# Expert mixture in tiles of 256 rows, with the first layer's weights held in the array and split once per tile

## The chip, the core and the metric

The kernel runs on one core of a Trainium2 chip. The metric is device time in microseconds of one execution; smaller is better. The engines are named TensorE (PE; its weight loads are PEld), VectorE (DVE), ScalarE (ACT), GpSimd (POOL) and SyncE (SP); a name with a q behind it is the engine's sequencer, which loads registers, waits on semaphores and issues DMAs.

## The reference

4096 rows (4 sequences of 1024) of 256 floats go through a windowed attention block and then through a mixture of 8 experts, of which each row uses 2:

```
x = x + layernorm(attention(layernorm(x)))
# mixture, on xn = layernorm(x):
raw  = softmax(xn @ gate)                       # [rows, 8]
g    = raw kept at its two largest, divided by their sum
h_e  = relu(xn @ W1[e] + b1[e])                 # 256 -> 512, for each expert e
y_e  = h_e @ W2[e] + b2[e]                      # 512 -> 256
x = x + layernorm(sum over e of g[e] * y_e)
```

Everything is float32.

## The kernel before

**Stages.** The kernel has four parts in time. A short start loads the input and the small weights. The attention stage runs over 16 steps of two row groups, all engines in an order written out by hand (`run_steps`, L44: each stage function has a lag, and at every step all stages run once in the listed order). Beside it the gate logits are made, each row's two experts are picked, and GpSimd scatters the normed rows into lists by expert in DRAM (`rows_in`, `send` L794, the indirect DMA at L797). Then comes the expert stage, then an end stage that weighs the two results of each row, norms, adds and stores.

**Lists and tiles.** Each expert has a list of up to 4096 rows and one tile more. Counts depend on the data, so the number of tiles is fixed at the worst case: TILES = 4096*2/128 + 7 = 71 tiles of 128 rows (L86). VectorE works out at run time which expert and which first row each tile has and writes them to `jobs` (L1180 to L1209). Lists are closed with blocks of filler rows (`end_lists`, L367), and tiles beyond the last list read spare filler blocks (L723).

**The expert stage.** A product of float32 quality is made from float32r operands: a value is split into a high part (rounded to float32r) and a low part (the rest), and three products are summed: high*low, high*high, low*high. For a tile, SyncE loads 128 rows (`load_rows`, L403). TensorE transposes them (`turn_rows`, two 128-wide transposes), ScalarE copies the result to the high part `xgh`, VectorE subtracts to get `xgl`. The first layer (`hidden`, L624) has the rows as the stationary operand and the weights as the moving one: a bias product and six products of 512 columns. ScalarE applies relu (`hr`), TensorE transposes the hidden rows (`turn_hidden`, four transposes), ScalarE and VectorE split them into `hTh` and `hTl`. The second layer (`outp`, L638) is a bias product and twelve products of 256 columns. VectorE copies the output (`copy_out`) and works out where the rows go (`number`), GpSimd scatters them (`scatter_back`, L549). TensorE's order at each step is: transposes of tile j, transposes of the hidden rows of tile j-2, first layer of tile j-1, second layer of tile j-2. The expert number of a tile comes to TensorE by register, five tiles packed into one load (`load_code`, L595).

**Weights.** SyncE loads both layers' weights of all experts during attention into memory that attention has finished with (`load_w`, L375). The first layer's are split beside attention: ScalarE makes `w1h` in `stage_rows` (L1339), GpSimd `w1l` in `low1` (L671), VectorE the last two pieces. The second layer's are split at the end of attention: ScalarE makes `w2h` in `high2` (L1374), VectorE `w2l` in `low2` (L1119), in two lots. `split_bias` (L1122) splits both layers' biases into three bf16 parts.

Of the kernel before, what the change touches and what calls it, by code (L numbers as in the profile page):

```python
# [28 lines left out]
P = 128  # L29
# [41 lines left out]
def build(nc, x, wqkvT, woT, bo, cw1, cb1, cw2, cb2, cw3, cb3, gate, w1, b1, w2, b2, consts, out):  # L71
# [13 lines left out]
    ROOM = N + P  # L85
    TILES = N * TOPK // P + E - 1  # L86
    SPARE = (E - 1) * P
# [15 lines left out]
    rows_back = nc.dram_tensor("rows_back", [TOPK * N + (TILES + 1) * P, D], F32, kind="Internal").ap()  # L103

    with ExitStack() as top:
# [19 lines left out]
        jobs = sb(top, "jobs", [1, 3, TILES], I32)  # L125
        mark = sb(top, "mark", [P, TILES])
        past = sb(top, "past", [P, TILES])
        tails = sb(top, "tails", [1, E], I32)
        fill = sb(top, "fill", [P, RW])
# [131 lines left out]
        lend = [V[:, :], NT * D + F + D]  # L261
        gw = carve(P, 5, NT)
        cnt = carve(P, 6, E)
        at = NT * D + (F + D + E * P) // 2
# [5 lines left out]
        ebase = con[:, P * 2 + E:P * 2 + 2 * E]  # L270
# [9 lines left out]
        s_wlast = sem("last_expert_weights_loaded1")  # L280
        s_wraw = [sem(f"expert_weights_loaded{n}") for n in range(2)]
        s_whi = [sem(f"weights_high{n}") for n in range(2)]
        s_wlo = [sem(f"weights_low{n}") for n in range(2)]
# [9 lines left out]
        s_hTp = sem("hidden_transposed")  # L293
# [15 lines left out]
        w1h = sb(ctx, "w1h", [P, E * EW], F32R)  # L309
        sb(ctx, "gap_q", [P, NT * RW - E * EW])  # L310
        alias = ExitStack()
        halo = 2 * PAD * D
        w1r = sb(alias, "w1r", [P, E * EW])
        sb(alias, "gap_kr", [P, halo])
        w2r = sb(alias, "w2r", [P, E * EW])
        alias.close()
        w1l = sb(ctx, "w1l", [P, E * EW], F32R)
        bias = sb(ctx, "bias", [P, F + D], BF16)
        sel = sb(ctx, "sel", [P, E * P], BF16)
        used = (F + D + E * P) // 2  # L320
        sb(ctx, "gap_k", [P, halo - used])
        alias = ExitStack()
        sb(alias, "skip_v", [P, E * EW])
        braw = sb(alias, "braw", [3 * E, F + D])
# [3 lines left out]
        w2h = sb(ctx, "w2h", [P, E * EW], F32R)  # L328
        xg = sb(ctx, "xg", [P, 4, RW])
        xoff = sb(ctx, "xoff", [P, 3])  # L330
        xid = sb(ctx, "xid", [P, 4], I32)
        xgh = sb(ctx, "xgh", [P, 2, KC, P], F32R)
        xgl = sb(ctx, "xgl", [P, 2, KC, P], F32R)
        ysb = sb(ctx, "ysb", [P, 4, D])
        hr = sb(ctx, "hr", [P, 2, F])
        hTh = sb(ctx, "hTh", [P, 2, FC, P], F32R)
        hTl = sb(ctx, "hTl", [P, 2, FC, P], F32R)
# [17 lines left out]
        parts = ((w1v, w1r, w1h, w1l), (w2v, w2r, w2h, w2l))  # L355
# [10 lines left out]

        def end_lists(eng, tail, lo, hi):  # L367

            for e in range(lo, hi):
                first = eng.value_load(tails[0:1, e:e + 1], min_val=0, max_val=E * ROOM - P)  # L370
                eng.dma_start(rows_in[ds(first, P), :], fill[:, :]).then_inc(tail, 16)

        def stage4_sp(sp):

            def load_w(e, part):  # L375
                if part == 0:

                    apart(sp, (s_prod, G * e + G), (s_wraw[0], 16 * e))
                else:
                    apart(sp, (s_wvp, G * e + G), (s_wvd, G * e + G))  # L380
                src, raw_w = parts[part][0:2]
                sp.dma_start(raw_w[:, ds(e * EW, EW)].rearrange("p (e c f) -> p e c f", e=1,
                                                                c=src.shape[2]),
                             src[:, ds(e, 1)]).then_inc(s_wlast if isinstance(e, int) and
                                                        e + part == E else s_wraw[part], 16)
# [5 lines left out]
            for n in range(3):  # L391
                r = slice(n * E, (n + 1) * E)
                sp.dma_start(braw[r, 0:F], b1).then_inc(s_braw, 16)
                sp.dma_start(braw[r, F:F + D], b2).then_inc(s_braw, 16)
# [8 lines left out]
            def load_rows(j, k):  # L403
# [3 lines left out]
                                      max_val=E * ROOM + SPARE - P)  # L407
                sp.dma_start(xg[:, k, :], rows_in[ds(first, P), :]).then_inc(s_xg[k], 16)
# [3 lines left out]
            for k in range(4):  # L412
                sp.wait_ge(s_yst[k], 16 * ((TILES + 3 - k) // 4))
# [15 lines left out]
        def stage4_act(act):  # L429
            def rows_high(j, k):  # L430
                act.wait_ge(s_xgp, j + 1)
                need(act, s_h, j - 1)
                k = k % 2
                nc.scalar.copy(xgh[:, k, :, :], psT[k][:, 0:D].rearrange("p (c m) -> p c m", c=KC)) \  # L434
                  .then_inc(s_xgh, 1)

            def hidden_high(j, k):
                act.wait_ge(s_hTp, j + 1)
                need(act, s_y, j - 1)
                k = k % 2  # L440
                nc.scalar.copy(hTh[:, k, :, :], psB[k][:, :].rearrange("p (c m) -> p c m", c=FC)) \  # L441
                  .then_inc(s_hTh, 1)

            def relu(j, k):
                act.wait_ge(s_h, j + 1)
                need(act, s_hTp, j - 1)
                k = k % 2
                nc.scalar.activation(hr[:, k, :], psA[k][:, 0:F], ACT.Relu).then_inc(s_hr, 1)  # L448

            run_steps(act, TILES, [(0, rows_high), (2, hidden_high), (1, relu)], 4)  # L450
# [26 lines left out]
        def stage4_dve(v, weights_of):  # L477
# [5 lines left out]
            def rows_low(j, k):  # L483
                v.wait_ge(s_xgh, j + 1)
                k2 = k % 2
                nc.vector.tensor_tensor(xgl[:, k2, :, :].rearrange("p c m -> p (c m)"), psT[k2][:, 0:D],  # L486
                                        xgh[:, k2, :, :].bitcast(F32).rearrange("p c m -> p (c m)"),
                                        ALU.subtract).then_inc(s_xgl, 1)

            def number(j, k):  # L490
# [4 lines left out]
                w = xg[:, k, D + 1:D + 2]  # L495
# [1062 lines left out]
```

## Time and profile before

| what | value |
|---|---|
| time, median of 3 runs | 770.91 us (769.98 to 771.27) |
| the profiled execution's own time | 769.45 us |
| its span, first to last instruction | 767.6 us |
| mean granted TensorE clock | 0.860 of full speed |
| PE, PEld busy | 588.6 us (77%), 507.5 us (66%) |
| DVE, ACT, POOL busy | 538.3 us (70%), 283.9 us (37%), 360.2 us (47%) |

Busy time is an average over stages with different limits, so it is read by stretch. The span begins with the start stage (to about 44 us), attention and routing go to about 434 us, the expert stage to about 715 us, and the end stage to 767.6 us. The 1.6 to 2 us between span and time lie around the program.

### The profile page before, as it was taken

Reading aid. Unit: us, or ns where it says so; the run is one execution under the profiler, and the core shown is the slowest. Engines: PE = TensorE matmul, PEld = TensorE weight load, DVE = VectorE, ACT = ScalarE, POOL = GpSimd, SP = SyncE. Lnnn points to the kernel's source line nnn. Section 1 sums busy time; section 2 is a strip of 40 time slices with the busy share of each in tenths; the row PEclk is TensorE's granted clock in tenths of the full one; section 3 lists DMA queues with packets and bytes.
Section 4 is the critical chain, followed back from the end, with each engine's and each line's share of the span. In section 5 each row is a group of like instructions: output and inputs, shape, how many; then the busy total and the mean of one; then the engine's idle time right before and its main releaser. Section 6 shows DMA issues by size and latency. Waiting matters only on the chain.

```text
span 767.6 us, 14224 instructions
## 1 busy us (share of the span) xinstructions
PE 588.6 (77%) x3575; PEld 507.5 (66%) x3611; DVE 538.3 (70%) x1239; ACT 283.9 (37%) x553; POOL 360.2 (47%) x370
## 2 busy tenths in 40 slices
PE   6978978888879845776740399999999999999200
PEld 3866878778768744665630288888888888888100
DVE  7569999999899878989758254444444444444395
ACT  2542234334343312113344034444434343443284
POOL 2204555547776767777787312222222222222296
PEclk9998999999897967777665599999999999999655
DMA  8141001001111020111114212222222222221583
GB/s 301 36 96 36 28 29 28 28 28 56 56 46 43 23 82 28 56 56 55 57 59 128 73 50 70 69 69 69 69 69 69 69 69 69 69 67 50 216 326 137
DMA packets 32105, 58.16 MB, mean 76 GB/s; under 512 B 5709, under 2 KB 21224, under 8 KB 31552
## 3 DMA queue, kind: packets, MB, share of 16 engines
q1 hardware_dynamic: 24288, 38.87, 15.5%
q0 software_dynamic: 6480, 17.77, 6.5%
q10 hardware_dynamic: 1296, 1.05, 0.5%
q8 instruction: 17, 0.28, 0.1%
q14 instruction: 24, 0.20, 0.1%
HBM read 32.21 MB, written 23.94 MB: 73 GB/s over the span
## 4 chain that ended last, share of the span: by engine, by line
PE 36%; issue 19%; POOL 18%; DVE 14%; DMA 1%; ACT 1%; DVEq 1%; POOLq 0%; SPq 0%; ACTq 0%
POOL rows_in L797 6%; PE psA L616 5%; PE psA L620 4%; PE psC L616 4%; PE psA L617 4%; PE psC L620 4%; PE psC L617 4%; PE psB L683 4%; POOL wval L662 4%; DVE raw L945 3%; PE psT L683 3%; POOL ln_var L757 2%; DVE wval L662 2%; DVE prod L933 1%; PE psC L612 1%
## 5 line engine op out<-in xcount | busy, mean ns | idle before, releaser
L551 POOL DMA_INDIRECT rows_back<-ysb,xid x71 | 68.1, 959 | 219.2 <-DVE xid L505 208.2
L1447 PE MATMUL psC<-con,wval 128*128 128x128 f32 x896 | 114.5, 293 | 8.0 <-POOL wval L662 7.3
L1447 PEld LDWEIGHTS psC<-con,wval 128*128 128x128 f32 x896 | 112.8, 209 | 8.5 <-issue 8.5
L486 DVE TENSOR_TENSOR xgl<-psT,xgh 128x256 fp32r<-128x256 f32 x71 | 30.1, 424 | 116.8 <-ACT xgh L434 116.7
L662 POOL TENSOR_TENSOR wval<-fw,V 128x1536 f32<-128x1536 f32 x32 | 95.5, 3004 | 17.0 <-DVE fw L985 13.8
L933 DVE TENSOR_TENSOR prod<-Q,K 128x1792 f32<-128x1792 f32 (+1 forms) x32 | 84.0, 2630 | 0.2
L616 PE MATMUL psC<-w2l,hTh 128*128 x284 | 76.2, 302 | 0.0
L448 ACT ACTIVATE hr<-psA 128x512 f32<-128x512 f32 x71 | 42.5, 599 | 75.3 <-PE psA L620 75.3
L617 PE MATMUL psC<-w2h,hTh 128*128 x284 | 70.0, 280 | 0.0
L616 PE MATMUL psA<-w1l,xgh 128*128 x142 | 69.5, 489 | 0.5 <-issue 0.5
L797 POOL DMA_INDIRECT rows_in<-xr,slots x56 | 58.1, 1037 | 20.8 <-issue 18.7
L434 ACT CAST xgh<-psT 128x256 fp32r<-128x256 f32 x71 | 26.5, 373 | 102.4 <-PE psT L683 102.4
L511 DVE TENSOR_TENSOR hTl<-psB,hTh 128x512 fp32r<-128x512 f32 x71 | 49.1, 691 | 19.8 <-ACT hTh L441 19.8
L945 DVE TENSOR_REDUCE raw<-prod 128x112 f32<-128x1792 f32 x32 | 62.9, 2006 | 0.0
L662 DVE TENSOR_TENSOR wval<-fw,V 128x256 f32<-128x256 f32 x32 | 59.0, 1885 | 3.1 <-DVE fw L985 1.7
L617 PE MATMUL psA<-w1h,xgh 128*128 x142 | 56.6, 398 | 0.0
L616 PEld LDWEIGHTS psC<-w2l,hTh 128*128 128x128 f32 x284 | 54.4, 192 | 0.2 <-issue 0.2
L1419 PE MATMUL psA<-wqkv,early 128*128 128x256 f32 x208 | 53.7, 416 | 0.0
L617 PEld LDWEIGHTS psC<-w2h,hTh 128*128 128x128 f32 x284 | 53.6, 189 | 0.0
L757 POOL TENSOR_TENSOR ln_var<-ln_moments,con 128x2 f32<-128x2 f32 x32 | 30.6, 957 | 48.4 <-DVE ln_moments L1009 48.3
L1460 PE MATMUL psB<-wo,attT 128*128 128x256 f32 x128 | 50.7, 566 | 0.0
L683 PE MATMUL psT<-con,xg 128*128 128x128 f32 x142 | 28.7, 285 | 27.7 <-DMA xg<-rows_in 26.8
(198 smaller groups left out, 1251.3 us busy)
## 6 DMA issues: line engine op xcount, KB each, us to landing
xg<-rows_in SPq DMA_DIRECT2D x71, 129.0 KB, 2.1
yp<-rows_back SPq DMA_DIRECT2D x16, 512.0 KB, 9.8
xs<-in_x SPq DMA_DIRECT2D x4, 1024.0 KB, 11.5
w1r<-in_w SPq DMA_DIRECT2D x8, 512.0 KB, 3.6
w2r<-in_w SPq DMA_DIRECT2D x8, 512.0 KB, 3.9
out_x<-fin SPq DMA_DIRECT2D x8, 512.0 KB, 2.6
rows_in<-fill SPq DMA_DIRECT2D x11, 129.0 KB, 3.1
rows_back<-ysb,xid POOLq DMA_INDIRECT x71, 2.5
```

The costliest lines, as they stand in the source:

```text
L551: nc.gpsimd.indirect_dma_start(rows_back, bass.IndirectOffsetOnAxis(ap=xid[:, k:k + 1], axis=0), ysb[:, k, :], None).then_inc(s_yst[k], 16)
L616: nc.tensor.matmul(bank, xh[:, c, :], wl[:, w], start=False, stop=False)
L617: nc.tensor.matmul(bank, xh[:, c, :], wh[:, w], start=False, stop=False)
L620: mm = nc.tensor.matmul(bank, xl[:, c, :], wh[:, ds(e * EW + c * n, n)], start=False, stop=(c == chunks - 1))
L662: return on.tensor_tensor(wval[:, c, lo * D:hi * D].rearrange("p (a d) -> p a d", d=DH), fw[:, c, lo * H:hi * H].rearrange("p (a o) -> p a ...
L683: mm = nc.tensor.transpose(dst[:, c * P:(c + 1) * P], src[:, c * P:(c + 1) * P], ident)
L797: nc.gpsimd.indirect_dma_start(rows_in, bass.IndirectOffsetOnAxis(ap=slots[:, g, n, i:i + 1], axis=0), rows[:, i, :], None).then_inc(s_sca ...
L933: nc.vector.tensor_tensor(prod[:, c, :].rearrange("p (w d) -> p w d", w=WIN), Q[:, ds(u * C + c, 1), 0:D] .to_broadcast([P, WIN, D]), K[:, ...
L945: nc.vector.tensor_reduce(raw[:, c, :], prod[:, c, :].rearrange("p (a d) -> p a d", d=DH), AX.X, ALU.add).then_inc(s_raw, 1)
L1419: mm = nc.tensor.matmul(bank[:, c * D:(c + 1) * D], lhsT[:, c, i, :], wqkv[:, i, n * D:(n + 1) * D], start=(i == 0), stop=(i == KC - 1))
L1447: mm = nc.tensor.matmul(psW[:, (i * C + c) * P:(i * C + c + 1) * P], wval[:, c, w * D + i * P:w * D + (i + 1) * P], ident, start=(w == 0), ...
L1460: mm = nc.tensor.matmul(psY[:, c * D:(c + 1) * D], attT[:, i, c, :], wo[:, i, :], start=False, stop=(c == C - 1 and i == KC - 1))
```

## The change

Tiles get 256 rows (`TM`, two `BLOCKS` of 128). TILES becomes 4096*2/256 + 7 = 39; filler and spare blocks, lists and result rows get the size of a tile. In the first layer the weights are now the stationary operand and the rows the moving one, so the hidden rows come out already transposed: `turn_hidden` is gone. The first bias is added by ScalarE in the relu, from a transposed copy `b1T` that SyncE loads at the start; the first layer's bias product is gone. The first layer's weights stay whole in memory and are split once per tile, by ScalarE and VectorE, in `tile_weights_high` and `tile_weights_low`. The second layer's weights take the first's place in the splitting beside attention; `high2` and `low2` are gone. The buffers of rows, numbers and results stay four deep, each twice as large. Two scatters go out per tile. The core of the diff:

```diff
-    ROOM = N + P
-    TILES = N * TOPK // P + E - 1
+    BLOCKS = 2
+    TM = BLOCKS * P
+    ROOM = N + TM
+    TILES = N * TOPK // TM + E - 1
...
+            sp.dma_start(b1T[:, :].rearrange("p (e c o) -> p e c o", c=FC, o=1),
+                         b1.rearrange("e (c p o) -> p e c o", p=P, o=1),
+                         allow_slow_non_contiguous=True).then_inc(s_b1, 16)
             sp.wait_ge(s_halo0, 4)
             sp.wait_ge(s_ks, 2)
             shift_down(K, s_khalo[0])
...
+            def tile_weights_high(j, k):
+                e = act.value_load(jobs[0:1, 0, ds(j, 1)], min_val=0, max_val=E - 1)
                 k = k % 2
+                need(act, s_h, 2 * j - 2)
+                need(act, s_tl, j - 1)
+                nc.scalar.copy(w1h[:, k, :], w1r[:, ds(e * EW, EW)]).then_inc(s_th, 1)
+
+            def hidden_parts(j, k):
+                e = act.value_load(jobs[0:1, 0, ds(j, 1)], min_val=0, max_val=E - 1)
+                k = k % 2
+                for n in range(2):
+                    act.wait_ge(s_h, 2 * j + n + 1)
+                    need(act, s_hTl, 2 * j + n - 1)
+                    for f in (2 * n, 2 * n + 1):
+                        at = (f % 2) * TM
+                        mv = nc.scalar.activation(hr[n][:, f % 2, :], psH[k][n][:, at:at + TM], ACT.Relu,
+                                                  bias=b1T[:, ds(e * FC + f, 1)])
+                    mv.then_inc(s_hr, 1)
+                    act.wait_ge(s_hr, 2 * j + n + 1)
+                    need(act, s_y, j - 1)
+                    nc.scalar.copy(hTh[:, k, 2 * n:2 * n + 2, :], hr[n]) \
+                      .then_inc(s_hTh, 1)
-            run_steps(act, TILES, [(0, rows_high), (2, hidden_high), (1, relu)], 4)
+            run_steps(act, TILES, [(0, tile_weights_high), (0, rows_high), (1, hidden_parts)], 4)
...
+            def tile_weights_low(j, k):
+                e = v.value_load(jobs[0:1, 0, ds(j, 1)], min_val=0, max_val=E - 1)
+                k = k % 2
+                v.wait_ge(s_th, j + 1)
+                nc.vector.tensor_tensor(w1l[:, k, :], w1r[:, ds(e * EW, EW)],
+                                        w1h[:, k, :].bitcast(F32), ALU.subtract).then_inc(s_tl, 1)
...
             def hidden_low(j, k):
-                v.wait_ge(s_hTh, j + 1)
                 k = k % 2
+                for n in range(2):
+                    v.wait_ge(s_hTh, 2 * j + n + 1)
+                    f = slice(2 * n, 2 * n + 2)
+                    nc.vector.tensor_tensor(flat(hTl[:, k, f, :]), flat(hr[n]),
+                                            flat(hTh[:, k, f, :].bitcast(F32)),
+                                            ALU.subtract).then_inc(s_hTl, 1)
...
+            run_steps(v, TILES, [(0, tile_weights_low), (0, rows_low), (1, hidden_low), (3, copy_out), (1, number), (1, weights)],
...
-                nc.gpsimd.indirect_dma_start(
-                    rows_back, bass.IndirectOffsetOnAxis(ap=xid[:, k:k + 1], axis=0),
-                    ysb[:, k, :], None).then_inc(s_yst[k], 16)
+                for b in range(BLOCKS):
+                    nc.gpsimd.indirect_dma_start(
+                        rows_back, bass.IndirectOffsetOnAxis(ap=xid[:, k, b:b + 1], axis=0),
+                        ysb[:, k, b, :], None).then_inc(s_yst[k], 16)
...
             def hidden(j, k):
+                apart(pe, (s_hr, 2 * j - 2),
+                      (s_xgh, j + 1))
+                pe.wait_ge(s_xgl, j + 1)
+                pe.wait_ge(s_tl, j + 1)
+                k = k % 2
+                for f in range(FC):
+                    bank = psH[k][f // 2][:, (f % 2) * TM:(f % 2 + 1) * TM]
+                    for c in range(KC):
+                        w = slice(c * F + f * P, c * F + f * P + P)
+                        nc.tensor.matmul(bank, w1l[:, k, w], xgh[:, k, c, :], start=(c == 0), stop=False)
+                        nc.tensor.matmul(bank, w1h[:, k, w], xgh[:, k, c, :], start=False, stop=False)
+                        mm = nc.tensor.matmul(bank, w1h[:, k, w], xgl[:, k, c, :], start=False,
+                                              stop=(c == KC - 1))
+                    if f % 2:
+                        mm.then_inc(s_h, 1)
...
             def outp(j, k):
+                e, k = expert(j, (k + 2) % 4), k % 2
+                for b in range(BLOCKS):
+                    bank = psC[k][:, b * D:(b + 1) * D]
+                    rows = slice(b * P, (b + 1) * P)
+                    nc.tensor.matmul(bank, sel[:, ds(e * P, P)], bias[:, :], start=True, stop=False)
+                    for f in range(FC):
+                        w = ds(e * EW + f * D, D)
+                        nc.tensor.matmul(bank, hTh[:, k, f, rows], w2l[:, w], start=False, stop=False)
+                        nc.tensor.matmul(bank, hTh[:, k, f, rows], w2h[:, w], start=False, stop=False)
...
-            run_steps(pe, TILES, [(0, load_code), (0, turn_rows), (2, turn_hidden), (1, hidden), (2, outp)], 4, 4)
+            run_steps(pe, TILES, [(0, load_code), (0, turn_rows), (1, hidden), (2, outp)], 4, 4)
```

## Rows read from the trace of the kernel before

**Rows 1.** Busy by stretch: start:end, length, then each engine's busy us.
```profile
500.00:550.00 50.00, 49.80 (x332) 42.85 (x337) 24.45 (x91) 19.96 (x39) 12.47 (x13) 1.00 0.21 68
```

**Rows 2.** Waits of the expert stage: who for whom, us, times, longest.
```profile
ACT hr L448 <- PE psA L620: 75.3, 71, 3.2
PE psC L612 <- ACT hTh L441: 0.8, 1, 0.8
```

**Rows 3.** TensorE in order of time: start, us, work; one tile's period.
```profile
560.98 0.38 PE L683 MATMUL psT<-con,xg 128*128 128x128 f32 x2
561.20 0.60 PE L683 MATMUL psB<-con,hr 128*128 128x128 f32 x4
561.63 0.38 PE L612 MATMUL psA<-bias,sel 128*128 128x512 bf16 x1
...
563.25 0.28 PE L612 MATMUL psC<-bias,sel 128*128 128x256 bf16 x1
...
564.79 0.38 PE L683 MATMUL psT<-con,xg 128*128 128x128 f32 x2
```

**Rows 4.** TensorE's register loads, one per four tiles: min/median/max ns, first to last.
```profile
L598 PEldq TENSOR_LOAD <-jobs x17: 296/299/306, 448.0 to 695.7; - x17
```

**Rows 5.** Groups by shape, expert stage: busy us, mean ns of one.
```profile
L441 ACT CAST hTh<-psB 128x512 fp32r<-128x512 f32 x71 | 41.7, 587 | 7.8 <-PE psB L683 3.5
L434 ACT CAST xgh<-psT 128x256 fp32r<-128x256 f32 x69 | 25.8, 373 | 83.4 <-PE psT L683 83.4
L511 DVE TENSOR_TENSOR hTl<-psB,hTh 128x512 fp32r<-128x512 f32 x71 | 49.1, 691 | 19.8 <-ACT hTh L441 19.8
L518 DVE COPY ysb<-psC 128x256 f32<-128x256 f32 x71 | 29.4, 414 | 1.1 <-PE psC L620 1.1
```

**Rows 6.** One line's instructions: ns min/median/max, first to last start.
```profile
L1339 ACT CAST w1h<-w1r x8: 1044/1045/1048, 174.2 to 406.8; 128x1024 fp32r<-128x1024 f32 x8
L1119 DVE TENSOR_TENSOR w2l<-w2r,w2h x8: 1194/1218/1225, 378.8 to 421.7; 128x1024 fp32r<-128x1024 f32 x8
L370 ACTq TENSOR_LOAD <-tails x4: 328/419/591, 409.1 to 413.3; - x4
```

**Rows 7.** In order of time: from the last row scatters to the first tile.
```profile
417.13 5.77 DVE L1119 TENSOR_TENSOR w2l<-w2r,w2h 128x1024 fp32r<-128x1024 f32 x5
417.60 1.59 POOL L797 DMA_INDIRECT rows_in<-early,slots  x1 [0.30 <-issue]
...
428.84 0.96 POOL L797 DMA_INDIRECT rows_in<-early,slots  x1 [0.30 <-issue]
...
434.25 0.66 PE L683 MATMUL psT<-con,xg 128*128 128x128 f32 x2 [26.34 <-DMA xg<-rows_in]
...
436.56 0.90 PE L616 MATMUL psA<-w1l,xgh 128*128 x1 [0.52 <-issue]
```

**Rows 8.** In order of time: the expert stage's last work.
```profile
714.23 0.68 PE L620 MATMUL psC<-w2h,hTl 128*128 x4
...
716.16 0.96 POOL L551 DMA_INDIRECT rows_back<-ysb,xid  x1 [0.59 <-issue]
```

**Rows 9.** In order of time: the start, around the new bias load's place.
```profile
30.03 5.99 SPq L703 DMA_DIRECT2D K<-K  x8
...
44.45 3.96 DVE L933 TENSOR_TENSOR prod<-Q,K 128x1792 f32<-128x1792 f32 x2
```

**Rows 10.** DMA queues (packets, MB, share of 16 engines) and issues (KB, us to landing).
```profile
q0 software_dynamic: 6480, 17.77, 6.5%
q10 hardware_dynamic: 1296, 1.05, 0.5%
xg<-rows_in SPq DMA_DIRECT2D x71, 129.0 KB, 2.1
w1r<-in_w SPq DMA_DIRECT2D x8, 512.0 KB, 3.6
gatew<-in_gate SPq DMA_DIRECT2D x1, 8.0 KB, 17.2
```

More of the change, by code:

```diff
@@ L327, in build @@
         sb(ctx, "gap_v", [P, halo])
[L328 to L337, printed above, removed]
+        w1h = sb(ctx, "w1h", [P, 2, EW], F32R)
+        w1l = sb(ctx, "w1l", [P, 2, EW], F32R)
+        xg = sb(ctx, "xg", [P, 4, BLOCKS, RW])
+        xoff = sb(ctx, "xoff", [P, 3, BLOCKS])
+        xid = sb(ctx, "xid", [P, 4, BLOCKS], I32)
+        xgh = sb(ctx, "xgh", [P, 2, KC, TM], F32R)
+        xgl = sb(ctx, "xgl", [P, 2, KC, TM], F32R)
+        ysb = sb(ctx, "ysb", [P, 4, BLOCKS, D])
+        hTh = sb(ctx, "hTh", [P, 2, FC, TM], F32R)
+        hTl = sb(ctx, "hTl", [P, 2, FC, TM], F32R)
+        psH = [[psA[0], psA[1]], [psB[0], psB[1]]]
         ctx.close()
@@ L354, in build @@
         w2v = w2.rearrange("e (c p) d -> p e c d", p=P)
-        parts = ((w1v, w1r, w1h, w1l), (w2v, w2r, w2h, w2l))
+        parts = ((w1v, w1r), (w2v, w2r))
         def experts(eng, body):
@@ L590, in turn_rows @@
                 need(pe, s_xgl, j - 1)
-                transposes(pe, xg[:, k, :], psT[k % 2], KC).then_inc(s_xgp, 1)
+                for b in range(BLOCKS):
+                    for c in range(KC):
+                        at = c * TM + b * P
+                        mm = nc.tensor.transpose(psT[k % 2][:, at:at + P],
+                                                 xg[:, k, b, c * P:(c + 1) * P], ident)
+                mm.then_inc(s_xgp, 1)
             codes = {}
@@ L624, in hidden @@
             def hidden(j, k):
-                apart(pe, (s_hr, j - 1),
+                apart(pe, (s_hr, 2 * j - 2),
                       (s_xgh, j + 1))
-                at, k = (k + 1) % 4 + 1, k % 2
-                product(pe, psA[k][:, 0:F], expert(j, at), xgh[:, k], xgl[:, k], w1h, w1l, KC, F, 0,
-                        lambda: apart(pe, (s_xgl, j + 1))) \
-                    .then_inc(s_h, 1)
-            def turn_hidden(j, k):
-                pe.wait_ge(s_hr, j + 1)
-                need(pe, s_hTl, j - 1)
-                k = k % 2
-                transposes(pe, hr[:, k, :], psB[k], FC).then_inc(s_hTp, 1)
+                pe.wait_ge(s_xgl, j + 1)
@@ L638, in outp @@
             def outp(j, k):
                 apart(pe, (s_ys, j - 1),
-                      (s_hTh, j + 1))
-                at, k = (k + 2) % 4, k % 2
-                product(pe, psC[k][:, 0:D], expert(j, at), hTh[:, k], hTl[:, k], w2h, w2l, FC, D, F,
-                        lambda: apart(pe, (s_hTl, j + 1))) \
-                    .then_inc(s_y, 1)
-            run_steps(pe, TILES, [(0, load_code), (0, turn_rows), (2, turn_hidden), (1, hidden), (2, outp)], 4, 4)
+                      (s_hTh, 2 * j + 2))
@@ new lines, in outp @@
+                e, k = expert(j, (k + 2) % 4), k % 2
+                for b in range(BLOCKS):
+                    bank = psC[k][:, b * D:(b + 1) * D]
[5 more added lines that the diff above has]
+                        nc.tensor.matmul(bank, hTh[:, k, f, rows], w2h[:, w], start=False, stop=False)
+                    if b == 0:
+                        apart(pe, (s_hTl, 2 * j + 2))
+                    for f in range(FC):
+                        mm = nc.tensor.matmul(bank, hTl[:, k, f, rows], w2h[:, ds(e * EW + f * D, D)],
+                                              start=False, stop=(f == FC - 1))
```

203 lines of the change are left out of this document (81 added, 122 removed).

## The prediction

> **What bounds the kernel now.** I read the busy time by stretch first. In the expert stage TensorE is busy 49.80 of 50 us at full granted clock (1.00, the 2.4 GHz level), VectorE 24.45, ScalarE 19.96, GpSimd 12.47 [rows 1]. The waits say the same: the others wait for TensorE (ScalarE 75.3 us for `psA`), and TensorE waited for ScalarE 0.8 us in all, once, on the last tile [rows 2]. So this stage is worth what TensorE's instructions take. It runs from the first transpose at 434.25 to the end of the last product at 714.23 + 0.68 = 714.91 [rows 7, 8]: 280.7 us of the span. Attention is bounded by other work that the change barely touches.
>
> The period of a tile, in order of time [rows 3]: two row transposes 0.22 us, four hidden transposes 0.43, then seven products of 512 columns from 561.63 to 563.25 (1.62, so 0.231 each), then thirteen of 256 columns to 564.79 (1.54, 0.1185 each): 3.81. The register loads, one per four tiles, give the mean: from 448.0 to 695.7 lie 16 turns, 15.48 us each [rows 4]. 4 x 3.81 = 15.24, so a turn has 0.24 us of loop and load beside the tiles; a tile costs 3.87. 71 x 3.87 = 274.8; the other 5.9 us are filling (2.3 from 434.25 to the first product at 436.56 [rows 7]), slower first tiles, and draining.
>
> **The steady expert stage.** A tile of 256 rows has on TensorE: four transposes at 0.11 = 0.44. In the first layer 4 x 2 x 3 = 24 products of 256 columns. The nearest rows are the second layer's, same shape and type: 0.1185; half a 512-column product is 0.1155. I take 0.117: 2.81. Second layer twice 1.54 = 3.08. Sum 6.33, plus 0.06 (a quarter of 0.24) = 6.39. Per 128 rows 3.19 against 3.87: gone are four transposes (0.43) and the bias product (0.23); the products themselves cost the same, 3,072 columns each way in either layer. But 39 tiles are 9,984 rows where 71 were 9,088. 39 x 6.39 = 249.2. The ends: I keep 5.9, less the 0.8 us of draining wait [rows 2] (the last tile's relu now lies beside the second layer of the tile before, 3.08 us), plus 0.4 for filling with twice the rows: 5.5. Stage 254.7, so **-26.0 us**. Bounds from the two column prices: 24 x 0.0015 x 39 = 1.4 us either way.
>
> **What must stay hidden in it.** ScalarE per tile: the weights' high part 1.045 [rows 6], the rows' 0.587, four relus of 256 columns at 0.373, or a quarter more, since no row here has the bias operand in this shape, two copies of 512 at 0.587 [rows 5]: 4.3 to 4.65. Its four new waits on its own last result or TensorE's halves I put at 0.2 each. It waits for registers twice (0.42 a load [rows 6], with its arithmetic about 0.6); the sequencer loads while the engine still copies, so perhaps 0.3 shows. About 5.5 of 6.39. In order: the first half of the hidden rows is ready 0.44 + 1.40 + 0.2 = 2.0 us into TensorE's step; relu and copy of both halves end near 5.2; the next tile's weights near 6.4; the next rows' transposes are done at 6.39 + 0.6 = 7.0. Cover 0.6 us, and TensorE uses each result a step later still. Queued behind ScalarE's wait for a half are only its own next weights. VectorE: 1.22 weights low [rows 6], 0.69 rows low, two hidden lows of about 0.65, copy about 0.69 [rows 5], numbers and register about 1.3: 5.2 of 6.39. GpSimd: two scatters of 0.96 [rows 8]. SyncE loads 258 KB per 6.39 us instead of 129 per 3.87; buffers four deep. TensorE's first layer now waits for `xgl` and `w1l` ahead of its first product, and the second layer and the next transposes stand behind that wait; both parts are due some 3 us into the step before, 4 us early. All of this costs nothing while that cover stands; each 0.1 us a tile by which an engine overruns 6.39 costs 3.9.
>
> VectorE's three subtractions now read two memory operands while GpSimd scatters. The rows: five such subtractions beside scatters took 5.77 us, 1.15 each, against 1.19 to 1.23 in all eight, so VectorE isn't held up; the scatters are: from 417.60 to 428.84 seven starts, 1.87 apart instead of 0.96 + 0.30 [rows 6, 7]. The Trainium skill ("SBUF — State Buffer", SBUF: two separate sides) says that the pair of ports which both engines share is an exclusive lock, held for a whole instruction by whichever came first. Read literally, that would let scatters hold VectorE too; it is a rival below.
>
> **The way into the stage.** GpSimd's last scatters end it: the six gaps above hold 11.24 - 6 x 1.26 = 3.7 us of stretching, under eight us of VectorE subtractions (`low2` 5.77, then two of `low_of`, 2.4) [rows 7]. `low2` goes; two remain, and a first tile's weights (1.2) join. 3.6 of 8.2 us of cause stay: 1.6 us of stretch, so -2.1. Less in `split_bias` and the `jobs` steps (39 columns for 71) may give 0.4 more. **-2.5**, bounds 0 and -4.5; what is late next is the same scatter chain. The doubled filler blocks land inside it. The first load has 258 KB: 129 KB took 2.1, 512 KB 3.6 [rows 10], so 2.6: **+0.5** (0 to 1.5).
>
> **The way out.** From TensorE's end to the last scatter's issue before: 716.16 + 0.96 - 714.91 = 2.2 [rows 8]. After: 0.1, a copy of 512 columns 0.69, 0.2, two scatters 0.96 + 0.30 + 0.96 = 3.2. **+1.0**. The end stage has no edit.
>
> **The bias load.** `b1T` moves 4,096 single floats, in SyncE's queue behind `gatew` and ahead of the halo rows of K (issued from 30.03, eight in 5.99 us) that VectorE needs at 44.45 [rows 9]. The queue of small pieces took 0.005 x 16 x 767.6 / 1296 = 0.047 us a packet, the one of scatters 0.065 x 16 x 767.6 / 6480 = 0.123 [rows 10]; over 16 engines 256 packets each: 12 to 31 us. `gatew`, issued before 5 us, landed 17.2 later, about 22 [rows 10]. So the bias ends at 34 to 53. Halo rows issued last at 36 plus about 2 to land are needed 6 us later. By the lower price it costs 0; by the upper about +11. I take 0: the lower comes from small direct loads, the nearest kind. In attention the two layers swap places, instruction for instruction: 0 (±0.5).
>
> **Sum.** -26.0 - 2.5 + 0.5 + 1.0 + 0 = -27.0. From the profiled execution's 769.45: 742.4. The median of the runs lies 1.5 above that execution: **743.9**. Own range 739 to 750.
>
> **Rivals.**
> 1. *ScalarE sets the pace.* For: 4.65 us of work, four self-made waits and two register loads on one engine in order; if nothing overlaps, 4.65 + 1.2 + 4 x 0.3 = 7.05. Against: the loads stand under the sequencer (ACTq) [rows 6], beside the engine's copies, and there is 0.6 us of cover. At a middle 6.75: 39 x 0.36 = +14: 758. Chance 0.11.
> 2. *The bias load holds up the halos*: 743.9 + 11 = 755. For: 4,096 pieces. Against: the lower price, and that nothing else is due in that queue between 22 and 30 us. Chance 0.08.
> 3. *VectorE is held by scatters.* If both scatters of a tile block it for their whole length, 5.2 + 1.92 = 7.1 a tile. Break-even with before is 6.39 + 27.0/39 = 7.08, so this is the first of the sides where nothing is won: 7.1 gives 771.6, and each further 0.1 us adds 3.9; with waits that don't overlap, 7.3: 779, slower than before. Against: the unstretched subtractions [rows 6, 7]. Chance 0.04, 0.03 of it slower.
> 4. *Narrow products carry a fixed price.* Half a 512-column product is 0.1155, a 256-column one 0.1185 [rows 3]: 0.003 at most, inside my bounds. Slower from 24 x 0.029 = 0.69 us a tile, a product at 0.146. The rows speak against it. Chance 0.01. The Trainium skill ("TensorE: Matmul & The Clock Gate", Back-to-back issue gap) gives about 81 ns for 128 columns and 131 for 512 in a stream of loads and products; halfway (my estimate, 98 ns) would make this change lose 24 x 0.098 - 12 x 0.131 = 0.78 us a tile, 30 us in all, 774. The trace has 231 ns for 512, so it does not agree here.
>
> **Chances.** Forecast 0.76, rivals 0.11, 0.08, 0.04, 0.01. Low end: -4.5 at the entrance and 1.4 us from the column price, 739, rounded on to 738. The high end takes in half of rivals 1 and 2: 758. About 0.2% (1.5 us) is what can be told from no change. Slower: rival 3's 0.03, rival 4's 0.01 and 0.01 of rival 2 with more than 27 us of delay: 0.05. Same 0.02. Faster 0.93.
>
> **What would show it.** Turns of four tiles 25.5 us apart on TensorE, at 1.00 clock and over 98% busy; first-layer products 0.117 apart. Rival 1: TensorE waits for `xgh` or `hTh`, ScalarE without waits for `psT`. Rival 2: the first product of attention after 46 us. Rival 3: subtractions over 1.3 us, TensorE waiting on `w1l` or `hTl`. The scatters before the stage should stretch in two or three gaps, not in five. I am wrong at the root if a turn takes over 26.5 us.

## The result, and the profile after

The changed kernel takes **742.74 us** (median of 4 runs, 741.72 to 744.35) against 770.46 for the kernel before beside it (4 runs, 769.98 to 771.27). The ratio is 0.964 (95% interval 0.962 to 0.966), 27.7 us less. The forecast was 743.9, range 738 to 758. The profiled execution took 742.9 us, its span is 741.0 (767.6 before), the mean granted clock 0.852.

The same stretch by engines as in [rows 1] (start:end, length, then PE, PEld, DVE, ACT, POOL busy, granted clock), kernel after:

```profile
500.00:550.00 50.00, 50.00 (x425) 49.24 (x424) 32.93 (x72) 35.04 (x63) 18.43 (x16) 1.00 0.26 81
```

TensorE fills all of it at clock 1.00, the 2.4 GHz level. ScalarE rose from 19.96 to 35.04 and VectorE from 24.45 to 32.93; both stay below. One tile of 256 rows on TensorE, in order of time (start, duration, work), answering [rows 3]:

```profile
561.10 0.60 PE L624 MATMUL psT<-con,xg 128*128 128x128 f32 x4
561.45 0.37 PE L655 MATMUL psA<-xgh,w1l 128*128 128x256 f32 x1
561.65 0.28 PE L656 MATMUL psA<-xgh,w1h 128*128 128x256 f32 x1
...
564.27 0.28 PE L657 MATMUL psA<-xgl,w1h 128*128 128x256 f32 x1
564.39 0.28 PE L669 MATMUL psC<-bias,sel 128*128 128x256 bf16 x1
...
567.49 0.60 PE L624 MATMUL psT<-con,xg 128*128 128x128 f32 x4
```

Starts give the cost, since durations overlap: transposes 561.10 to 561.45, 0.35; first layer to 564.39, 2.94; second layer to 567.49, 3.10. Together 6.39 for 256 rows, 3.20 per 128 where it was 3.87 [rows 3, 4]. The register loads, one per four tiles (min/median/max ns, first to last start), say the same over the whole stage:

```profile
L633 PEldq TENSOR_LOAD <-V x9: 297/301/306, 450.3 to 655.1; - x9
```

(655.1 - 450.3) / 8 = 25.6 us a turn; 25.5 was forecast. The waits of the stage from 440 to 680 (who for whom, us, times, longest), answering [rows 2]; those of GpSimd and of `hTl` are left out:

```profile
...
DVE w1l L512 <- issue: 30.4, 36, 1.6
ACT V L460 <- PE psA L657: 21.8, 19, 3.0
ACT V L460 <- PE psB L657: 18.0, 18, 1.0
ACT xgh L440 <- PE psT L624: 18.0, 35, 0.8
...
ACT w1h L450 <- issue: 10.8, 34, 0.6
```

ScalarE still waits for TensorE, and no row has TensorE waiting for anyone. (The relu writes to memory that is named `V`.) The register load ahead of ScalarE's weights shows as 10.8 us over 36 tiles, 0.3 a tile, as put; the one ahead of VectorE's as 0.8 (30.4 over 36).

**Where the 26.6 us of span went.** The boundaries of before are in [rows 7, 8]; those of the changed kernel are its first transposes and its last four products:

```profile
431.70 1.08 PE L624 MATMUL psT<-con,xg 128*128 128x128 f32 x4 [24.59 <-DMA xg<-rows_in]
...
685.38 0.64 PE L677 MATMUL psC<-w2h,hTl 128*128 x4
```

| part | forecast | measured |
|---|---|---|
| expert stage, first transposes to last product's end | 280.7 to 254.7: -26.0 | 431.70 to 686.02 = 254.3: -26.3 |
| way in, first load included | -2.5 + 0.5 = -2.0 | 434.25 to 431.70: -2.55 |
| way out, last product's end to last scatter's end | 2.2 to 3.2: +1.0 | 2.2 to 4.2: +2.0 |
| end stage, from there to the end of the span | 0 | 50.5 to 50.8: +0.3 |
| sum | -27.0 | -26.6 |

### The profile page after: what moved, and what is told of

It is laid out like the page before. It is cut to its first block, busy times and chain, and to the rows that moved or that the text cites. A ratio compares the mean times of both kernels' runs of the same rounds, so it can differ in the third digit from the quotient of the medians.

```text
span 741.0 us, 13773 instructions
## 1 busy us (share of the span) xinstructions
PE 562.6 (76%) x3870; PEld 517.4 (70%) x3871; DVE 557.7 (75%) x1087; ACT 339.4 (46%) x645; POOL 379.0 (51%) x377
## 4 chain that ended last, share of the span: by engine, by line
PE 33%; issue 20%; POOL 19%; DVE 13%; DMA 2%; ACT 1%; DVEq 1%; POOLq 0%; SPq 0%; ACTq 0%
POOL rows_in L835 7%; PE psC L672 5%; PE psC L677 5%; PE psC L673 5%; POOL wval L697 4%; DVE raw L985 3%; PE psA L655 3%; PE psA L656 3%; PE psA L657 3%; PE psB L656 2%; PE psB L657 2%; PE psB L655 2%; PE psT L624 2%; POOL ln_var L795 2%; DVE prod L973 1%
## 5 line engine op out<-in xcount | busy, mean ns | idle before, releaser
L582 POOL DMA_INDIRECT rows_back<-ysb,xid x78 | 92.0, 1180 | 171.5 <-DVE xid L531 158.2
L672 PE MATMUL psC<-w2l,hTh 128*128 x312 | 84.1, 303 | 0.0
L673 PE MATMUL psC<-w2h,hTh 128*128 x312 | 77.4, 281 | 0.0
L512 DVE TENSOR_TENSOR w1l<-w1r,w1h 128x1024 fp32r<-128x1024 f32 x39 | 47.8, 1225 | 31.7 <-issue 30.4
L1334 ACT ACTIVATE xm<-xs,ln_shift 128x256 f32<-128x256 f32 x32 | 14.5, 500 | 81.4 <-POOL ln_shift L806 81.4
L1430 PEld LDWEIGHTS psA<-wqkv,early 128*128 128x128 f32 x208 | 45.4, 223 | 7.6
L677 PE MATMUL psC<-w2h,hTl 128*128 x312 | 49.8, 282 | 0.0
L655 PE MATMUL psA<-xgh,w1l 128*128 128x256 f32 x160 | 47.7, 298 | 0.1
L540 DVE TENSOR_TENSOR hTl<-K,hTh 128x512 fp32r<-128x512 f32 x39 | 27.0, 693 | 26.9 <-ACT hTh L465 26.9
L450 ACT CAST w1h<-w1r 128x1024 fp32r x39 | 41.0, 1051 | 11.8 <-issue 11.6
```

What stands on the lines that cost most here:

```text
L512: nc.vector.tensor_tensor(w1l[:, k, :], w1r[:, ds(e * EW, EW)], w1h[:, k, :].bitcast(F32), ALU.subtract).then_inc(s_tl, 1)
L582: nc.gpsimd.indirect_dma_start(rows_back, bass.IndirectOffsetOnAxis(ap=xid[:, k, b:b + 1], axis=0), ysb[:, k, b, :], None).then_inc(s_yst[ ...
L655: nc.tensor.matmul(bank, w1l[:, k, w], xgh[:, k, c, :], start=(c == 0), stop=False)
L672: nc.tensor.matmul(bank, hTh[:, k, f, rows], w2l[:, w], start=False, stop=False)
L673: nc.tensor.matmul(bank, hTh[:, k, f, rows], w2h[:, w], start=False, stop=False)
L677: mm = nc.tensor.matmul(bank, hTl[:, k, f, rows], w2h[:, ds(e * EW + f * D, D)], start=False, stop=(f == FC - 1))
```

## The experiments

All are edits of the changed kernel. Where a text below compares with the changed kernel, its 742.74 us or its span of 741.0 is meant. The ratios are to the kernel before, run beside each (771.1 to 771.5).

### Is it the tile size or the order of operands?

Tiles of 128 rows again, with the weights stationary (`e1_tiles128`):

```diff
-    BLOCKS = 2
+    BLOCKS = 1
```

> The changed kernel with tiles of 128 rows again (71 of them), first layer still weight-stationary, weights split per tile. Theory (the two halves of the change need each other): a tile has 24 first-layer products of 128 columns whose 24 weight loads cannot be faster than the transposes of 128 columns are today (0.09 to 0.11 us apart), so 2.1 to 2.6 us, plus 0.2 of transposes and 1.54 of second layer: 3.9 to 4.4; ScalarE has about 3.3 us of work a tile and its waits, some 4.2 in all, and the weights' copy of 1.05 is now paid 71 times. Pace 4.2 to 4.6, 71 tiles 298 to 327 us instead of 249.6: 790 to 820 us, slower than before the change. Rival (products cost their columns only, 0.06 each, and all else hides): 0.2 + 1.44 + 1.54 = 3.2, 227 us: 720, faster than the change.

Measured 810.5 us, ratio to before 1.050 (1.049 to 1.052). In order of time on TensorE:

```profile
560.88 0.38 PE L624 MATMUL psT<-con,xg 128*128 128x128 f32 x2
...
561.27 0.28 PE L657 MATMUL psB<-xgl,w1h 128*128 128x128 f32 x1
561.38 0.27 PE L655 MATMUL psB<-xgh,w1l 128*128 128x128 f32 x1
...
565.26 0.38 PE L624 MATMUL psT<-con,xg 128*128 128x128 f32 x2
```

A product of 128 columns still takes 0.11 us, where one of 256 takes 0.12. Half the columns save almost nothing, so the 24 products cost 2.7 us for 128 rows instead of 2.94 for 256: a tile takes 4.39 us, over before's 3.87. TensorE still bounds the stage (busy 50.00 of 50 us). The stationary order alone loses 39 us. What sets the floor of 0.11 is not shown: the weight loads are busy 50.00 of 50 us in this run, but they are so too in `e10_b2_in_copy` below, where products of 256 columns start 0.12 apart.

Now the other way: transposes, and then bias products too, put back into the 256-row kernel; their results are overwritten and not used (`e3_transposes_back` has the first loop, `e4_transposes_bias_back` both):

```diff
                 e, k = expert(j, (k + 2) % 4), k % 2
+                for _ in range(2):
+                    for q in range(4):
+                        nc.tensor.transpose(psC[k][:, q * P:(q + 1) * P], ident, ident)
+                for _ in range(4):
+                    nc.tensor.matmul(psC[k][:, 0:D], sel[:, ds(e * P, P)], bias[:, :], start=True,
+                                     stop=True)
```

> The changed kernel with eight transposes a tile put back on TensorE ahead of the second layer (of a constant, into a bank that is overwritten next; nobody waits for them): the instructions that the change took away. Theory (TensorE's instruction stream is the bound): eight at 0.0875 to 0.11 are 0.70 to 0.88 us a tile, 39 tiles +27 to +34: 770 to 777 us. Rival (the transposes were hidden beside something): +0 to +10.

> As the one before, and four bf16 products of 256 columns a tile put back as well, the columns of the first layer's bias product. This is TensorE's old work per row in tiles of 256. Theory: 4 x 0.117 x 39 = +18 on top of the transposes, 788 to 795 us: larger tiles alone would then have made the kernel 20 us slower than the 770.5 of before, as 39 tiles at twice the old 3.87 are 302 us against 274.8. Rival (the change gains by its larger tiles): under 771.

e3: 775.46 us, ratio 1.005 (1.003 to 1.007). Its span is 32.9 over the changed kernel's: 312 transposes, 0.105 each. e4: 793.07, ratio 1.029 (1.027 to 1.030), 17.6 more: 156 products of 256 bf16 columns, 0.113 each (transposes of the next tile 569.69 to 577.40 apart: 7.71 us a tile, 3.86 per 128 rows, before's 3.87). This is TensorE's old work per row in the new tiles, though not the old order of operands. By it, tiles of 256 rows alone would have cost 22 us, for 39 of them are 9,984 rows where 71 small ones were 9,088. Neither half wins; together they win 28: with 256 rows the stationary order costs hardly more than the old one (24 products 2.94 us, where 12 of 512 columns at 0.231 took 2.77), and with it go the transposes of the hidden rows and the first bias product, 50 us by e4, which is more than the added rows cost.

Four more tiles (`e2_four_more_tiles`), the filler blocks and the spare rows with them:

```diff
-    TILES = N * TOPK // TM + E - 1
+    TILES = N * TOPK // TM + E - 1 + 4
```

> The changed kernel with 43 tiles instead of 39; the four more read filler rows, so the marginal price of a tile is measured by itself. Theory (TensorE's steady pace of 6.40 us sets the stage, filler or not): +25.6 us, 768.3 (767 to 770). Rival (the stage is partly set by something that comes once, at its doors, and late tiles run in its shadow): less than +20 us.

Measured 768.77, ratio 0.997 (0.996 to 0.998): +26.0 for four tiles, 6.5 each. Four times 6.39 is 25.6; the 0.4 us left over is within the spread of the runs. The stage is tiles times TensorE's period.

### How much cover had ScalarE?

The forecast gave it 0.6 us a tile. A copy in front of its weights, of 1,016 and of 2,032 columns, the result not used (`e5_one_copy_more`, `e6_two_copies_more`):

```diff
+                if not (isinstance(j, int) and j < 2):
+                    need(act, s_more, j - 2)
+                    nc.scalar.copy(more[:, 0:2032], w1r[:, 0:2032]).then_inc(s_more, 1)
                 nc.scalar.copy(w1h[:, k, :], w1r[:, ds(e * EW, EW)]).then_inc(s_th, 1)
```

> The changed kernel with one more copy a tile on ScalarE (1,016 columns, about 1.04 us, to memory that nobody reads, from tile 2 on). Measures the cover over ScalarE. It waits for TensorE about 1.6 us a tile in the changed kernel's trace. Theory (that wait is real slack): 0 to +3 us. Rival (ScalarE's order already sets the pace in part, my forecast saw only 0.6 us of cover): the overrun of 0.44 us a tile shows, +17 us.

> As the one before with a copy of 2,032 columns, about 1.9 us a tile. Theory: 1.6 us is slack and the rest shows, 0.3 to 0.5 us a tile, +11 to +20 us, and TensorE's granted clock stays at full. Rival (only 0.6 us of cover): +1.3 us a tile, +50 us. If slack is larger than both say: under +8.

e5: 743.56 (ratio 0.964, 0.962 to 0.966); e6: 744.30 (0.965, 0.964 to 0.967). Neither shows a cost per tile; e6's tiles are still 6.39 apart. Its stretch 500 to 550, and ScalarE in order of time:

```profile
500.00:550.00 50.00, 50.00 (x425) 49.24 (x424) 32.41 (x69) 46.95 (x73) 21.02 (x16) 1.00 0.26 84
```

```profile
562.84 1.90 ACT L454 COPY more<-w1r 128x2032 f32<-128x2032 f32 x1 [0.17 <-issue]
564.64 1.04 ACT L455 CAST w1h<-w1r 128x1024 fp32r x1
```

ScalarE has 0.17 us of idle time before this copy and 0.31 in the mean (10.7 us over 35 tiles). From 440 to 680 TensorE waits once, 0.9 us. The unburdened kernel's ScalarE shows where the room was:

```profile
560.17 1.05 ACT L450 CAST w1h<-w1r 128x1024 fp32r x1 [0.28 <-issue]
561.74 0.59 ACT L440 CAST xgh<-psT 128x512 fp32r<-128x512 f32 x1 [0.51 <-PE psT L624]
563.42 0.84 ACT L460 ACTIVATE V<-psA,b1T 128x256 f32<-128x256 f32 x2 [1.09 <-PE psA L657]
564.29 0.62 ACT L465 CAST hTh<-V 128x512 fp32r<-128x512 f32 x1
...
566.53 1.05 ACT L450 CAST w1h<-w1r 128x1024 fp32r x1 [0.23 <-issue]
```

Its idle time is 0.28 + 0.51 + 1.09 = 1.88 us of the 6.39. The relu pair ends at 564.26 and the copy that waits for it begins at 564.29: 0.03 (0.11 a tile earlier), where 0.2 had been put, four times. The cover is at least the 1.8 us that e6's copy takes up (562.84 to 564.64). The expectation for e6 had counted the 1.6 us of waits for TensorE alone and let the rest of the copy show, 11 to 20 us in all; 1.6 us came, near the spread of the runs.

### What stretches the scatters ahead of the stage?

GpSimd's last row scatters end the way in. The forecast shared their stretch out by VectorE's time beside them. Five subtractions of 1,024 columns put back there, results not used, once each waiting for the one before (`e7_subtractions_back`), once running into each other as in the kernel before (`e12_subtractions_unlinked`, which writes to `w1l`'s two halves in turn and waits only for the subtraction before the last). The edit of e7; `jop` is what waits:

```diff
+            for n in range(5):
+                jop(V_.tensor_tensor(w1l[:, 1, :], w1r[:, n * EW:(n + 1) * EW],
+                                     w1r[:, (n + 1) * EW:(n + 2) * EW], ALU.subtract))
             for u in (NU - 3, NU - 1):
                 low_of(v, nc.vector, u)
```

> The changed kernel with five subtractions of 1,024 columns put back on VectorE beside the last row scatters, where the second layer's low parts were made (on data that nobody reads). Theory (they stretch GpSimd's scatters, which are the way into the expert stage): the scatters' end comes 1.6 to 2.5 us later, and the kernel takes that much more: 744.3 to 745.3. Rival (the entrance came earlier for another reason): no stretch, 742.7, or a delay that the wait for the first rows hides.

e7: 743.75 (742.07 to 744.78), ratio 0.963 (0.962 to 0.965), within noise of the changed kernel. Here first the changed kernel, then e7, in order of time:

```profile
416.04 2.36 DVE L706 TENSOR_TENSOR w2l<-w2r,w2h 128x1024 fp32r<-128x1024 f32 x2
416.40 1.69 POOL L835 DMA_INDIRECT rows_in<-early,slots  x1 [0.30 <-issue]
418.31 1.22 DVE L512 TENSOR_TENSOR w1l<-w1r,w1h 128x1024 fp32r<-128x1024 f32 x1
418.40 1.97 POOL L835 DMA_INDIRECT rows_in<-early,slots  x1 [0.30 <-issue]
...
425.73 0.96 POOL L835 DMA_INDIRECT rows_in<-early,slots  x1 [0.30 <-issue]
```

```profile
417.22 6.27 DVE L1246 TENSOR_TENSOR w1l<-w1r 128x1024 fp32r<-128x1024 f32 x5
417.47 1.81 POOL L835 DMA_INDIRECT rows_in<-early,slots  x1 [0.30 <-issue]
419.59 0.96 POOL L835 DMA_INDIRECT rows_in<-early,slots  x1 [0.31 <-issue]
...
425.95 1.97 POOL L835 DMA_INDIRECT rows_in<-early,slots  x1 [0.30 <-issue]
```

In the changed kernel the scatter of 418.40 begins 0.09 us after a subtraction and ends at 420.37, 0.84 after that subtraction (418.31 + 1.22 = 419.53). The one of 416.40 begins in the middle of another and is stretched by the rest of it; e7's first ends 0.84 after its subtraction too (417.22 + 1.226, then 419.28). In e7 the subtractions begin 1.26 us apart, for each waits. A scatter and the pause behind it also take 0.96 + 0.30 = 1.26: the two run in step, the four scatters from 419.59 to 423.39 begin 0.15 to 0.2 us before the next subtraction and take 0.96, so the five cost nothing after the first. The expectation of 1.6 to 2.5 us missed. This reading was put to a test of its own:

> The five extra subtractions of e7 again (their results are not used), but none waits for the one before it, as in the kernel before. In e7 each waited, they began 1.26 us apart, as far apart as the scatters (0.96 + 0.30), and only 1 of the 5 scatters beside them was stretched (1.81 us); in the trace of before, where they begin 1.14 us apart, four scatters in a row were stretched (1.59, 1.96, 1.97, 1.96). Theory (a scatter that begins while a subtraction runs waits for that one to end, so the phase decides, not how many there are): the subtractions begin 1.14 us apart and at least three scatters beside them and the two of the second layer are stretched to 1.5 to 2.0 us; the stretch in all is 3 to 4.5 us against 1.9 in e7 and 1.7 in the changed kernel; first transposes 1.3 to 2.8 us later after the same routing, time 744 to 746. Rival (the count of subtractions decides, and each now costs little): stretch within 0.5 us of e7's, time as e7's 743.8.

```profile
416.98 5.76 DVE L1248 TENSOR_TENSOR w1l<-w1r 128x1024 fp32r<-128x1024 f32 x5
417.25 1.79 POOL L835 DMA_INDIRECT rows_in<-early,slots  x1 [0.30 <-issue]
419.34 1.96 POOL L835 DMA_INDIRECT rows_in<-early,slots  x1 [0.30 <-issue]
421.60 1.97 POOL L835 DMA_INDIRECT rows_in<-early,slots  x1 [0.30 <-issue]
423.88 1.97 POOL L835 DMA_INDIRECT rows_in<-early,slots  x1 [0.30 <-issue]
...
428.68 0.96 POOL L835 DMA_INDIRECT rows_in<-early,slots  x1 [0.30 <-issue]
```

Four in a row are stretched. From the first of the last seven scatters to the end of the last, less the 8.52 us that seven take unhindered, the stretch is 1.8 us in the changed kernel, 1.9 in e7, 3.9 in e12 and 3.7 before [rows 7]; in the ten traces left, none of which has extra subtractions, it is 1.5 to 2.1. The time is 744.69 (743.77 to 745.67, ratio 0.966, 0.965 to 0.967), 2.0 over the changed kernel, though their ranges overlap. The same number of subtractions costs nothing or 2 us of stretch, by phase. The subtractions themselves are not held up: 1.225 to 1.226 us each in e7, beside scatters too.

### The bias load

`b1T` moved from the start of SyncE's queue to the place behind V's last halo shift (`e8_bias_load_late`):

```diff
             shift_up(V, s_vhalo[1])
+            sp.dma_start(b1T[:, :].rearrange("p (e c o) -> p e c o", c=FC, o=1),
+                         b1.rearrange("e (c p o) -> p e c o", p=P, o=1),
+                         allow_slow_non_contiguous=True).then_inc(s_b1, 16)
```

> The changed kernel with the load of 4,096 single floats issued behind the halo rows instead of ahead of them. In the changed kernel's trace the first product of attention comes 0.9 us later than before, at 45.34. Theory A (the small pieces stand in the way of the start's loads): it goes back to 44.5, and the kernel gains 0 to 0.9 us, most of it lost again in attention's own waits. Theory B (the 0.9 us are chance): no change beyond 0.3 us.

Measured 744.0 (742.39 to 744.53), ratio 0.963 (0.962 to 0.965): no gain. The first halo row and the first product of attention, changed kernel and then e8, beside 30.03 and 44.45 before [rows 9]:

```profile
30.92 5.98 SPq L738 DMA_DIRECT2D K<-K  x8
45.34 3.96 DVE L973 TENSOR_TENSOR prod<-Q,K 128x1792 f32<-128x1792 f32 x2
```

```profile
31.36 5.98 SPq L738 DMA_DIRECT2D K<-K  x8
45.78 3.96 DVE L973 TENSOR_TENSOR prod<-Q,K 128x1792 f32<-128x1792 f32 x2
```

Without the load at the start the product comes later still. Over the twelve experiments it begins anywhere from 44.38 (e2, load at the start) to 47.04 (e1, the same), so the 0.9 us needs no load to explain it. The spread is there before the halo rows are issued: the product begins 14.42 us behind their first issue in before, in the changed kernel and in e8 alike, as in e2 (29.96) and e1 (32.62). What makes that issue vary is open.

The changed kernel's trace also has the load itself, its issue and the us from there to its landing:

```profile
5.46 0.76 SPq L746 DMA_DIRECT2D b1T<-in_b  x1
DMA to landing us min/median/max: 19.2/19.2/19.2
```

It landed at 24.7, 6 us before the first halo row was issued. Behind the halo rows, in e8, it took 4.3 us to land.

### The way out

Here the copy of the second layer's result comes first in VectorE's step instead of fourth (`e9_copy_out_first`):

```diff
-            run_steps(v, TILES, [(0, tile_weights_low), (0, rows_low), (1, hidden_low), (3, copy_out), (1, number), (1, weights)],
+            run_steps(v, TILES, [(3, copy_out), (0, tile_weights_low), (0, rows_low), (1, hidden_low), (1, number), (1, weights)],
```

> The changed kernel with VectorE's copy of a tile's output first in its step instead of fourth. In the changed kernel's trace the last scatter ends 4.2 us after TensorE's last product, where I forecast 3.2: the scatters of the last tile but one were still going. Theory (their copy stood behind the hidden rows' low parts of a later tile): the last two tiles' scatters no longer follow back to back, the exit falls to about 3.2 us, -0.5 to -1.5 us in all. Rival (it is GpSimd's own two scatters in a row that stretch): no change.

Measured 742.0 (741.29 to 743.43), ratio 0.963 (0.962 to 0.965): 0.7 less, which the medians can't tell from nothing. The traces can. Changed kernel, then e9:

```profile
682.53 0.28 PE L669 MATMUL psC<-bias,sel 128*128 128x256 bf16 x1 [0.23 <-issue]
682.92 0.96 POOL L582 DMA_INDIRECT rows_back<-ysb,xid  x1 [3.72 <-DVE xid L531]
...
686.06 0.69 DVE L547 COPY ysb<-psC 128x512 f32<-128x512 f32 x1 [2.64 <-PE psC L677]
...
689.23 0.96 POOL L582 DMA_INDIRECT rows_back<-ysb,xid  x1 [0.30 <-issue]
```

```profile
685.65 0.69 DVE L547 COPY ysb<-psC 128x512 f32<-128x512 f32 x1 [2.43 <-PE psC L677]
687.13 0.96 POOL L582 DMA_INDIRECT rows_back<-ysb,xid  x1 [0.90 <-DVE ysb L547]
688.39 0.96 POOL L582 DMA_INDIRECT rows_back<-ysb,xid  x1 [0.30 <-issue]
```

In the changed kernel six scatters stand in line from 682.92 on, since two tiles' copies end within 1.3 us, and the last tile's wait for them: 4.1 us from the last copy's start to the end. In e9 they wait for their copy alone: 3.7. TensorE's pause of 0.23 is gone. From the last product's end to the last scatter's end are 3.7 us, where 3.2 had been expected; the changed kernel has 4.2, and four others with the old order (e5, e7, e8, e12) have 4.15 to 4.3. What is left over 3.2 is a delay: from the copy's end (686.34) to its scatter are 0.79 us. The kernel before has the same, 0.78, from the end of its last copy at 715.38 to its last scatter at 716.16 [rows 8]:

```profile
714.96 0.42 DVE L518 COPY ysb<-psC 128x256 f32<-128x256 f32 x1 [1.12 <-PE psC L620]
```

### A version that beats both

TensorE is the bound, so what else can leave it? The second layer's bias product, two per tile, goes; VectorE adds the bias in the copy that it makes anyway, from `b2b`, the eight bias rows in all 128 partitions, which SyncE now loads in the expert stage; the splitting of that bias on VectorE goes too (`e10_b2_in_copy`):

```diff
+                e = v.value_load(jobs[0:1, 0, ds(j, 1)], min_val=0, max_val=E - 1)
...
-                nc.vector.tensor_copy(ysb[:, k, :, :].rearrange("p b d -> p (b d)"), psC[k % 2][:, :])
+                nc.vector.tensor_tensor(ysb[:, k, :, :], psC[k % 2][:, :].rearrange("p (b d) -> p b d", b=BLOCKS),
+                                        b2b[:, ds(e * D, D)].rearrange("p (o d) -> p o d", o=1)
+                                        .to_broadcast([P, BLOCKS, D]), ALU.add)
...
-                    nc.tensor.matmul(bank, sel[:, ds(e * P, P)], bias[:, :], start=True, stop=False)
```

> The changed kernel with the second bias added by VectorE in the output copy, from a broadcast table of all experts' biases, instead of by two TensorE products a tile; the splitting of that bias is gone from VectorE too. Theory (TensorE's stream is still the bound): 2 x 0.12 us a tile less, 39 tiles -9.4, and 0 to -1.5 at the entrance: 731.5 to 733.5. Rival (the copy with a second operand and a register makes VectorE late, or the weight loads set the pace, busy 98%): less than -5.

Measured **733.58**, ratio 0.951 (0.950 to 0.953). In order of time, two tiles' transposes, and VectorE's group by shape (busy, mean ns):

```profile
556.89 0.60 PE L630 MATMUL psT<-con,xg 128*128 128x128 f32 x4
563.03 0.60 PE L630 MATMUL psT<-con,xg 128*128 128x128 f32 x4
```

```profile
L553 DVE TENSOR_TENSOR ysb<-psC,b2b 128x512 f32<-128x512 f32 x17 | 11.7, 691 | 3.9 <-issue 3.2
```

A tile takes 6.14, 0.25 less, and the addition takes 0.69 as the copy did (0.68). `e11_best` has e8's, e9's and e10's edits together:

> The two above together with the bias load behind the halo rows: the version meant to beat both kernels. Theory: the gains add, -10 to -12 us: 731 to 733. Rival: with the bias products gone another engine is next, and less is left.

Measured **731.56** (731.11 to 732.80), ratio 0.949 (0.948 to 0.950), 39.7 us under the kernel before beside it (771.25). Of the 2.0 us under e10, e9's edit has its reason in the way out; e8's had none by itself; as the two ranges touch (e10's lowest run is 732.48), the share of either is open.

## Why the prediction was right, and where it was off

- **The bound, and the stage.** Right: TensorE fills the stage before and after, and the stage is a count times its period. e2 shows it by count, e3 and e4 by price.
- **The terms of a tile** cancel. Four transposes took 0.35 (0.44 put, at the 0.11 of [rows 3]); 24 products 2.94 (2.81 put: 0.119 apart, and 0.20 for the first behind the transposes); the second layer 3.10 (3.08); the turn's share 0 (0.06), for starts are 6.39 or 6.40 apart throughout. The sum is 6.39 as forecast, by errors of -0.09, +0.13, +0.02 and -0.06; that they cancel is luck. The first layer's term went past its stated bounds: 0.13 a tile is 5 us, where 1.4 had been given.
- **ScalarE's cover** was mis-sized: at least 1.8 us, not 0.6. The step that failed is "four new waits at 0.2 each" (0.03 to 0.11 where it can be seen) and the reading of a chain in order as the engine's full load. The relu with a bias takes 0.47, as the upper bound put it, the copies of the hidden rows 0.62 (0.587 put). Rival 1 fell; its chance of 0.11 was for a risk that a copy of 1.9 us more a tile did not bring about (e6).
- **The way in** was near in size (-2.55 for -2.0) and wrong in its mechanism. Of the -3.1 us at the last scatter's end, 1.9 is less stretch (2.1 put) and 1.2 is that the chain came earlier, 416.40 for 417.60 [rows 7] (0.4 put). That 1.2 is not shown to be the change's: without extra subtractions or small tiles the same scatter begins between 415.51 (e4) and 417.46 (e9), a spread of 2 us. Two gaps stretched, as forecast. But stretch does not follow VectorE's share of time, it follows phase: e7 and e12. The first load took +0.55, as put.
- **Rival 3** fell: in 39 tiles the subtraction of the weights took 1.218 to 1.228 us. It is the scatter beside it that pays, 1.44 us for 0.96 at 563.27, and GpSimd has room (busy 18.43 of 50). The Trainium skill ("SBUF — State Buffer", SBUF: two separate sides) says that whichever of the two starts first holds the shared pair for its whole instruction. The trace agrees for scatters behind a subtraction (that of 418.40 ends 0.84 after it); for subtractions behind a scatter it does not, since in e7 four of them began with a scatter under way and took 1.226.
- **Rival 4** fell for 256 columns, yet it names what is true for 128: 0.111 us a product, so half the columns save 0.008 us. Where between the two sizes the price stops falling no run shows. The Trainium skill ("TensorE: Matmul & The Clock Gate", Back-to-back issue gap) gives 81 ns for 128 columns and 131 for 512 in such a stream; here they are 111 (e1) and 231 [rows 3]. The 98 ns that the prediction calls halfway is its estimate a third of the way between those two figures; halfway is 106. The prediction's sum does not use it.
- **The way out** cost 1.0 us more than put: 0.6 from copy to scatter (0.79 measured in e9, 0.2 put, though the trace of before has 0.78) and 0.4 of scatters in line. The end stage's +0.3 was put at 0 and stays unexplained.
- **The bias load** cost nothing, as put, but its price was wrong: it was to land at 34 to 53 us, from a price per packet of 12 to 31 us in line behind `gatew`, and landed at 24.7. Having landed before the halo rows are issued, it cannot stand in their way, so rival 2 falls; e8 agrees.
- **The range** has a slip: -4.5 at the entrance is 2.0 below the sum's -2.5, and with the 1.4 of the column price that gives 740.5, not 739.

So the total was off by 0.4 us of span (-26.6 for -27.0), less than several of its terms.

## What to carry to other kernels

A larger tile that adds rows and an operand order that is dear on small tiles can each lose and yet win together: price them as a pair, per row of real work. Where one engine fills a stage, an operation that another engine can fold into a copy it makes anyway is worth its full time (e10: two small products a tile, 9 us). To learn the cover of the next engine, add up all its idle time over one period, then try it with added work; latencies put in by hand between its own instructions hid room that was there.

## What the runs showed of the hardware

- Float32r products on TensorE at full clock, each with its own weights: 0.231 us apart for 512 columns [rows 3], 0.119 for 256, 0.111 for 128. The 128-column product is hardly cheaper than the 256-column one.
- A scatter that GpSimd issues during a VectorE subtraction of 1,024 columns with two operands in memory ends 0.84 us after it: 0.96 us becomes up to 1.97. With starts 1.14 us apart four in a row are caught, with starts 1.26 apart one of five.
- A load of 4,096 single floats took 0.76 us to issue and landed 19.2 us later among the start's loads, 4.3 us later behind the halo rows (e8), with no visible effect on the work behind it.
- The first product of attention began between 44.38 and 47.04 us in kernels that are nearly alike up to there, so a single profile can't tell one microsecond in that part.
